# Cross-attention and expert feed-forward on one core: first projections reordered, low weight parts on VectorE, first query and key transfers split by part

**Profiler page.** One profiled execution on the slowest core, in us unless ns is written; L12 is line 12 of the kernel. 1 busy time (PEld: TensorE's weight loads), 2 busy tenths in 40 slices (PEclk: granted clock), 3 DMA queues, 4 the chain that ended last, 5 costly groups with the idle time before them and its releaser, 6 DMA issues.

```text
span 1359.0 us, 22678 instructions
## 1 busy us (share of the span) xinstructions
PE 1323.2 (97%) x8882; PEld 760.3 (56%) x8882; DVE 632.4 (47%) x1257; ACT 982.4 (72%) x1145; POOL 286.4 (21%) x286
## 2 busy tenths in 40 slices
PE   4889999999999999999999999999999999999997
PEld 3444344444444444444444443324888888888887
DVE  4353254235326325423532631211657777777773
ACT  3568988888888888888888889998232445555553
POOL 1000011002002001100200200220000467777635
PEclk9999999999999999999999999999999999999999
DMA  6566774488389468558737936832533567777864
GB/s 155 143 136 160 124 158 137 113 132 210 104 127 186 149 105 172 147 110 133 208 103 130 184 118 80 154 128 87 178 124 124 180 174 187 195 187 187 195 124 47
DMA packets 119433, 196.85 MB, mean 145 GB/s; under 512 B 22752, under 2 KB 71904, under 8 KB 119328
## 3 DMA queue, kind: packets, MB, share of 16 engines
q1 hardware_dynamic: 99456, 161.44, 50.2%
q0 software_dynamic: 19584, 33.59, 12.5%
q10 hardware_dynamic: 288, 0.39, 0.2%
HBM read 118.99 MB, written 61.83 MB: 133 GB/s over the span
## 4 chain that ended last, share of the span: by engine, by line
PE 89%; ACT 5%; DVE 2%; issue 1%; SPq 1%; DMA 1%; POOL 0%; POOLq 0%; DVEq 0%; ACTq 0%
PE acc L1438 25%; PE score L1477 19%; PE score L1414 18%; PE score L1495 9%; PE misc L1322 6%; PE misc L1335 6%; ACT probs L742 5%; PE misc L1358 2%; PE misc L1343 2%; SPq L478 1%; PE misc L1350 1%; PE misc L1373 0%; POOL out L698 0%; DMA keys<-key_parts 0%; DMA xn<-x 0%
## 5 line engine op out<-in xcount | busy, mean ns | idle before, releaser
L742 ACT ACTIVATE probs<-score 128x1024 f32<-128x1024 f32 (+1 forms) x832 | 788.7, 1041 | 132.3 <-PE score L1414 126.2
L1438 PE MATMUL acc<-probs,values 128*32 128x512 f32 (+1 forms) x3328 | 412.5, 600 | 1.4 <-ACT probs L742 0.4
L1414 PE MATMUL score<-queries,keys 48*128 48x512 f32 (+1 forms) x1664 | 311.9, 449 | 3.6 <-DMA keys<-key_parts 2.6
L1414 PEld LDWEIGHTS score<-queries,keys 48*128 48x128 f32 (+1 forms) x1664 | 126.9, 180 | 260.5 <-ACT probs L742 200.2
L1438 PEld LDWEIGHTS acc<-probs,values 128*32 128x32 f32 (+1 forms) x3328 | 81.2, 109 | 181.2 <-issue 134.3
L625 POOL DMA_DIRECT2D ctx_raw<-ctx_t x32 | 23.4, 732 | 684.5 <-DVE ctx_lo L854 683.6
L752 ACT ACTIVATE gelu<-score 128x512 f32<-128x512 f32 (+1 forms) x100 | 57.3, 581 | 95.8 <-PE score L1477 94.1
L685 POOL DMA_INDIRECT gathered<-norm_scr,gather_row x64 | 81.3, 1270 | 202.6 <-DVE gather_row L1132 186.8
L1477 PE MATMUL score<-tok_hi,gu_hi 128*128 128x512 f32 (+1 forms) x400 | 120.8, 383 | 0.0
L1477 PE MATMUL score<-tok_lo,gu_hi 128*128 128x512 f32 (+1 forms) x400 | 120.1, 382 | 0.0
L1477 PE MATMUL score<-tok_hi,gu_lo 128*128 128x512 f32 (+1 forms) x400 | 120.1, 381 | 0.0
(11 more groups left out here) (185 smaller groups left out, 1440.9 us busy)
## 6 DMA issues: line engine op xcount, KB each, us to landing
keys<-key_scr SPq DMA_DIRECT2D x180, 200.2 KB, 9.3
key_scr<-key_parts SPq DMA_DIRECT2D x45, 512.0 KB, 5.2
gu_raw<-w_gu SPq DMA_DIRECT2D x17, 1024.0 KB
ctx_raw<-ctx_t POOLq DMA_DIRECT2D x24, 512.0 KB, 4.3
queries<-query_scr SPq DMA_DIRECT2D x180, 64.0 KB, 2.8
d_raw<-w_d SPq DMA_DIRECT2D x17, 512.0 KB
query_scr<-query_parts SPq DMA_DIRECT2D x15, 512.0 KB, 4.8
norm<-xn SPq DMA_DIRECT2D x224, 32.0 KB
```

The source lines that it names most:

```text
L742: act.activation(probs[0:rows, n % RING, 2 * pair:2 * pair + 2, :], score[k % 3][0:rows, :, :], ACT.Sigmoid, scale=SCALE).then_inc(probs_d ...
L1414: mm = pe.matmul(score[k % 3][0:rows, g, :], keys[quarter % KEY_RING][of, pair, P * st:P * st + rows], queries[half][of, e, pair, :], star ...
L1438: mm = pe.matmul(acc[32 * c:32 * (c + 1), :], values[b % 2][0:rows, st, half, c, :], probs[0:rows, n % RING, c, :], start=(st == 0), stop= ...
```

**Starting point.**

| what | value |
| --- | --- |
| time, median of 3 runs | 1366.72 us (1365.53 to 1369.01) |
| the profiled execution's own time | 1360.84 us |
| its span | 1359.0 us |
| busy, TensorE matmul (PE) | 1323.2 us, 97% |
| busy, ScalarE (ACT) | 982.4 us, 72% |
| busy, VectorE (DVE) | 632.4 us, 47% |
| busy, GpSimd (POOL) | 286.4 us, 21% |
| the chain that ended last, by engine | PE 89%, ACT 5%, DVE 2% |
| first scores on TensorE begin | 29.86 us |

**Computes.**

```python
def _L0_xattn_ref(query, key, value, Wq, Wk, Wv, Wo):      # 8 batches, query 512 rows, key = value = ctx, 1601 rows, E = 256
    B, L, E = query.shape
    H, D = (NUM_HEADS, HEAD_DIM)                            # 16 heads of 16
    scale = D ** (-0.5)
    q = (query @ Wq.T).reshape(B, L, H, D) * scale
    k = (key @ Wk.T).reshape(B, -1, H, D)
    v = (value @ Wv.T).reshape(B, -1, H, D)
    scores = jax.nn.sigmoid(jnp.einsum('blhd,bshd->bhls', q, k))
    o = jnp.einsum('bhls,bshd->blhd', scores, v).reshape(B, L, E)
    return o @ Wo.T
...
x = x + _L0_xattn_ref(_layernorm(x, axis=-1), ctx_1024, ctx_1024, ...)
x = x + _L0_ffn_ref(_layernorm(x, axis=-1), ...)            # 16 experts of 64 tokens for each batch, and a shared one
```

**Modification.** VectorE takes over the subtraction that gives the low parts of the query and key weights from GpSimd. ScalarE makes the high part of the value weights as well, and norms only two of the four row tiles; VectorE norms the other two. The three parts of the first K and Q products are issued one by one: the first K part (high weights by high context) ahead of the transposes, the others after them. The first V product no longer waits for the copies of the query parts, and its low weights are made ahead of the low query part. The transfers of the high parts of the first keys and queries are issued without waiting for the low parts, those of the queries from the queues of GpSimd and ScalarE, those of the keys from SyncE's.

```diff
--- before.py
+++ after.py
@@ -309,11 +309,11 @@
         w_split = sem("w_split")
         gates_in = sem("gates_in")
         w_first_hi = sem("w_first_hi")
-        w_first_lo = sem("w_first_lo")
         ctx_first_hi = sem("ctx_first_hi")
         ln_first = sem("ln_first")
         first_hi = sem("first_hi")
         first_queries_in = sem("first_queries_in")
+        first_copies_in = sem("first_copies_in")
         mask_step = sem("mask_step")
         ctx_in = [sem(f"ctx_in{i}") for i in range(2)]
         ctx_split = sem("ctx_split")
@@ -374,6 +374,8 @@
         W2 = (w_hi, w_lo)
 
         PRODUCTS = ((0, 0), (0, 1), (1, 0))
+
+        FIRST_PRODUCTS = ((0, 0), (1, 0), (0, 1))
         STORE = 32
 
         x_rows = x.rearrange("(b t p) d -> b p t d", b=B, p=P)
@@ -384,7 +386,7 @@
         @block.sync
         def _(sp):
             sp.dma_start(xn[:], x_rows[0]).then_inc(x_in, 16)
-            for w in (WQ, WK, WV, WO):
+            for w in (WK, WQ, WV, WO):
                 sp.dma_start(w_raw[:, w], w_attn[w].rearrange("(k p) d -> p k d", p=P)
                              ).then_inc(attn_w_in[w], 16)
             sp.dma_start(gate[:, :, 0:E], gate_t.rearrange("(k p) e -> p k e", p=P)).then_inc(gate_in, 16)
@@ -470,19 +472,22 @@
                     sp.dma_start(logits_t[E * b:E * (b + 1), P * t:P * (t + 1)], of[TURN * t:TURN * t + E, :]
                                  ).then_inc(gates_in, 16)
 
-            def place_keys(quarter, kc, arrived):
+            def place_keys(quarter, kc, arrived, parts=(0, 1)):
                 s0, n, _ = chunk_of(kc)
                 e, buf = quarter % 2, KEY_ORDER.index(("K", 0, 0, kc)) % 2
                 for j, part in enumerate(KEY_PART):
-                    for g in range(2):
+                    for g in range(2 if part in parts else 0):
                         sp.dma_start(
                             keys[quarter][stack_rows(j, g), :, s0:s0 + n].bitcast(F32),
                             key_parts[buf][scratch_rows(e, g), part, 0:n].bitcast(F32)
                             ).then_inc(arrived, 16)
 
             def first_keys(kc):
+                if kc == 0:
+                    sp.wait_ge(first_hi, COUNT["K", 0, 0, kc])
+                    place_keys(0, kc, first_keys_in[kc], (0,))
                 sp.wait_ge(misc_copied, COUNT["K", 0, 0, kc])
-                place_keys(0, kc, first_keys_in[kc])
+                place_keys(0, kc, first_keys_in[kc], (0, 1) if kc else (1,))
                 if kc == 0:
                     sp.wait_ge(misc_copied, COUNT["Q", 0, 0])
                     for j, part in enumerate(QUERY_PART):
@@ -634,12 +639,16 @@
             pool.wait_ge(const_ready, 1)
             pool.affine_select(out=ident[:], in_=ident[:], compare_op=ALU.not_equal, fill=1.0, base=0,
                                pattern=[[-1, P]], channel_multiplier=1).then_inc(const_ready, 1)
-            for i, w in enumerate((WQ, WK)):
-                pool.wait_ge(w_first_hi, i + 1)
-                pool.tensor_tensor(w_lo[:, w], w_raw[:, w], w_hi[:, w].bitcast(F32), ALU.subtract
-                                   ).then_inc(w_first_lo, 1)
-            for kc in range(1, NCH):
-                load_ctx(0, kc)
+            pool.wait_ge(w_first_hi, 3)
+            load_ctx(0, 1)
+            load_ctx(0, 2)
+
+            pool.wait_ge(first_hi, COUNT["Q", 0, 0])
+            for g in range(2):
+                pool.dma_start(queries[0][ROWS * g:ROWS * g + HD, 0, :, :].bitcast(F32),
+                               query_parts[0][2 * HD * g:2 * HD * (g + 1), 0, :].bitcast(F32)
+                               ).then_inc(first_copies_in, 16)
+            load_ctx(0, 3)
             def place_norm(b):
 
                 pool.wait_ge(post_stored, STORE * (b + 1))
@@ -712,22 +721,28 @@
         def _(act):
             act.wait_ge(const_ready, 2)
             act.activation(rs_mean[:, 0:1], part_iota[:].bitcast(F32), ACT.Sigmoid).then_inc(ln_first, 1)
-            for i, w in enumerate((WQ, WK)):
+            def weight_hi(w):
                 act.wait_ge(attn_w_in[w], 16)
                 act.activation(w_hi[:, w], w_raw[:, w], ACT.Copy).then_inc(w_first_hi, 1)
+
+            weight_hi(WK)
             act.wait_ge(ctx_in[0], 16)
             act.activation(ctx_hi[:], ctx_raw[0][:], ACT.Copy).then_inc(ctx_first_hi, 1)
+            weight_hi(WQ)
+            weight_hi(WV)
             act.wait_ge(ln_first, 2)
-            for t in range(TT):
+            for t in range(2):
                 last = act.activation(xn[:, t, :], xn[:, t, :], ACT.Identity, bias=rs_mean[:, t:t + 1],
                                       scale=rs[:, t:t + 1])
-            last.then_inc(xn_ready, 1)
+            last.then_inc(ln_first, 1)
             for task, hi in zip(FIRST, (nt_hi[:, 0, :], nt_hi[:, 1, :], key_parts[0][:, 0, :],
                                         query_parts[0][:, 0, :])):
                 act.wait_ge(misc_full, COUNT[task])
                 act.activation(hi, first_bank[task], ACT.Copy).then_inc(first_hi, 1)
-            act.wait_ge(misc_copied, COUNT["Q", 0, 0])
-            for j, part in enumerate(QUERY_PART):
+            act.wait_ge(first_hi, COUNT["Q", 0, 0])
+            for j, part in ((1, 0), (2, 1)):
+                if part:
+                    act.wait_ge(misc_copied, COUNT["Q", 0, 0])
                 for g in range(2):
                     act.dma_start(queries[0][ROWS * g + HD * j:ROWS * g + HD * (j + 1), 0, :, :].bitcast(F32),
                                   query_parts[0][2 * HD * g:2 * HD * (g + 1), part, :].bitcast(F32)
@@ -834,10 +849,15 @@
             s = Count()
             ln = Count()
 
+            def weight_lo(w):
+                dve.wait_ge(w_first_hi, (WK, WQ, WV).index(w) + 1)
+                dve.tensor_tensor(w_lo[:, w], w_raw[:, w], w_hi[:, w].bitcast(F32), ALU.subtract
+                                  ).then_inc(w_split, 1)
+
             def split_weight(w):
                 dve.wait_ge(attn_w_in[w], 16)
                 dve.tensor_copy(w_hi[:, w], w_raw[:, w]).then_inc(w_split, 1)
-                dve.wait_ge(w_split, 2 * (WV, WO).index(w) + 1)
+                dve.wait_ge(w_split, 4)
                 dve.tensor_tensor(w_lo[:, w], w_raw[:, w], w_hi[:, w].bitcast(F32), ALU.subtract
                                   ).then_inc(w_split, 1)
 
@@ -894,7 +914,8 @@
             def query_chunk(task):
                 _, b, half = task
                 if (b, half) == (1, 0):
-                    dve.wait_ge(first_queries_in, STACK_DMAS)
+                    dve.wait_ge(first_queries_in, STACK_DMAS - 32)
+                    dve.wait_ge(first_copies_in, 32)
                     dve.wait_ge(queries_in[0], STACK_DMAS)
                 else:
                     wait_past(dve, query_written[half], 16 * (b - 1 + half))
@@ -1031,10 +1052,17 @@
             dve.wait_ge(ln_first, 1)
             dve.scalar_tensor_tensor(out=rs_mean[:], in0=mv[:, :, 0], scalar=-1.0, in1=rs[:],
                                      op0=ALU.mult, op1=ALU.mult).then_inc(ln_first, 1)
+            for t in range(2, TT):
+                last = dve.tensor_scalar(xn[:, t, :], xn[:, t, :], mv[:, t, 0:1], rs[:, t:t + 1],
+                                         ALU.subtract, ALU.mult)
+            last.then_inc(xn_ready, 1)
+            weight_lo(WK)
             split_ctx(0, 0)
-            for task in FIRST:
+            weight_lo(WQ)
+            for task in FIRST[:3]:
                 copy_out(task)
-            split_weight(WV)
+            weight_lo(WV)
+            copy_out(FIRST[3])
             for task in BEFORE[len(FIRST):]:
                 copy_out(task)
 
@@ -1377,8 +1405,9 @@
             def product(task):
                 kind, b = task[:2]
                 bank = first_bank.get(task, misc)
-                if task not in FIRST:
-                    wait_past(pe, misc_copied, COUNT[task] - 1)
+
+                if task not in BEFORE[:len(FIRST) + 1]:
+                    pe.wait_ge(misc_copied, COUNT[task] - 1)
                 if kind == "K":
                     mm = key_product(task, bank)
                 elif kind == "V":
@@ -1418,7 +1447,8 @@
 
             def wait_queries(b, half, e):
                 if (b, half, e) == (0, 0, 0):
-                    pe.wait_ge(first_queries_in, STACK_DMAS)
+                    pe.wait_ge(first_queries_in, STACK_DMAS - 32)
+                    pe.wait_ge(first_copies_in, 32)
                 elif half == 0:
                     pe.wait_ge(queries_in[0], 2 * STACK_DMAS * b + STACK_DMAS)
                 else:
@@ -1440,14 +1470,35 @@
                 mm.then_inc(quad_done, 1)
 
 
+            def first_part(bank, w, of, j):
+                a, c = FIRST_PRODUCTS[j]
+                for k in range(KC):
+                    mm = pe.matmul(bank, W2[a][:, w, k, 0:P], of[c][:, k, :],
+                                   start=(j == 0 and k == 0), stop=(j == 2 and k == KC - 1))
+                return mm
+
+
```

(23 more changed lines are left out.)

**After the run.** Change in run time: -0.31%.

The changed kernel took 1360.48 us (median of 16 runs, 1354.97 to 1362.55), the kernel before 1365.07 us beside it (16 runs, 1359.69 to 1369.01). The ratio is 0.9969 with a 95% interval of 0.9959 to 0.9979: faster by 0.31%, which is 4.2 us of 1365.07.

What follows compares the result with a forecast made beforehand. The prologue was taken as bound by a serial chain from row norm to first scores, not throughput. Terms gave 5.1 us, less 0.7 for transfers, net 4.4: 1366.7 - 4.4 = 1362.3 us, range 1359.0 to 1365.8.

Steps and rivals of the forecast that it cites:

- the 0.3% that the forecast named as its bound: Whole kernel: the bound between faster and no change; faster was given 0.53, no change 0.40, slower 0.07.
- The gain comes back at the end nearly whole: After the prologue: TensorE has no idle time from 120 us on, so the chain's gain shifts everything behind it.
- The first V product without its wait: Prologue, TensorE: V no longer waits for VectorE's low query part and split of the value weights; 2.47 us idle saved.
- without its slow pace: Prologue, first V product: running at the faster pace, estimated at 1.24 us of the 5.1 us.
- Half of the norm on VectorE: Prologue, row norm: half of 2.07 us moves to VectorE beside ScalarE, gaining about 1.0 us.
- One part of the K product ahead of the transposes: Prologue, TensorE: one third of K, 0.85 of 2.56 us, moves into idle time; 0.4 us counted.
- The deduction of 0.7 us for the transfers: SyncE's last six of eighteen transfers can't move the full 5.1 us, and the next keys reuse their buffer; 0.7 us off.
- The loads of ctx and weights start as before: Prologue loads: context and weight loads keep their start times; no gain or loss counted.
- The strongest way to the slower side: Transfers land later on shared DMA engines, norm delayed, first scores gain nothing, buffer wait adds 2 us: 1369 us; slower 0.07.

**Why the forecast of 1362.3 us was right, and which of its steps missed.**

The main cause of the 4.2 us is that the serial prologue ahead of the first scores got shorter, above all because the first V product no longer waits for VectorE. The prologue has two branches that both must end before the first scores: on TensorE the K, Q and V products and the keys of the other heads, and beside it the transfers that place the query and key parts. The change makes the products end 5.2 us earlier (the last of them is cast at 24.80 us and not at 29.96). The last query transfer of ScalarE's queue, issued 3.4 us earlier (21.2 and not 24.6 us), landed at 26.7 us, 2.1 us earlier at most, so that the first scores came 3.1 us earlier. The earlier start passes to the start of quarter 1, the point at which the main loop turns to the second set of keys, and behind that nothing changes: over eight profiled kernels the own time less that start was 1288.0 to 1288.2 us, or up to 1.5 us more where TensorE was slow there.

For the whole gain both branches have to move. With the value part alone on the kernel before (the high part of the value weights made by ScalarE, their low part ahead of the low query part, and the first V product without its wait), the products ended 3.9 us earlier, but the scores waited 1.95 us for the queries, and the time was 1364.01 us beside 1363.38, a ratio of 1.0003 (0.9989 to 1.0016), a gain of 1.5 us at most. With the wait of the first V product and the old order of its low weights put back into the changed kernel it took 1362.52 us, a ratio of 0.9989 (0.9975 to 1.0002), where the whole change has 0.9969 (0.9959 to 0.9979). The two intervals just overlap, but none of those twelve executions took less than 1360.89 us, and ten of the changed kernel's sixteen did. So the V product's start carries some 2.7 of the 4.2 us, and alone it gives at most 1.5.

That the time came out near the forecast is in part luck. The forecast counted 4.4 us off 1366.72 us, a median of three executions; over sixteen the kernel before took 1365.07, and the changed one 1360.48, which is 1.8 us below the forecast time. The gain of 0.31% has an interval of 0.21 to 0.41%, on both sides of the 0.3% that the forecast named as its bound. And two steps erred in opposite directions, as told below.

Point by point:

- "The gain comes back at the end nearly whole": right for the median, but not in each execution. Between 120 and 1340 us TensorE is idle for only 2.1 us, as long in both profiles, and all of a gain at quarter 1 does reach the end. Between the first scores and quarter 1, however, stands a race that the forecast did not see. GpSimd's load of 512 KB of context goes out next to the last of twelve small key transfers: in each of the six traces without a held load, 7.0 us behind the first of SyncE's twelve issues. In four of them these took 7.54 us, and the load came second; in two, one issue ran longer, and the load came first. Where the load was issued 0.24 and 0.44 us ahead of the last one, that one took 4.15 and 4.17 us to land; where it came 0.05 to 0.07 us behind or was held back, 1.72 to 1.81 us. The profiled execution of the changed kernel lost this race and the one before won it, so both start quarter 1 at 72.71 us. With the load held until the keys were in, the changed kernel took 1356.79 us and the kernel before 1360.87: faster by 3.4 and 2.3 us, and still 4.1 us apart, though measured on two chips. So the race costs both kernels time, and the change's gain is not made by it.
- The first V product without its wait, 2.47 us, and without its slow pace, 1.24 us (what the 5.1 us hold besides 1.0, 0.4 and 2.47; an estimate from the 2.94 and 1.70 us of the two V products): right. No run shows the 1.24 us by themselves; in their place the traces show that this product, from its start to its copy, took 2.97 us before, where the granted clock was 0.53 and 0.62 (22 to 24 and 24 to 26 us), and 1.57 us in the changed kernel, where it was 1.00 (18 to 22 us). It started at 18.36 us, where the Q product ended, and its copy began at 19.93 instead of 25.05 us, 5.1 us earlier, the very sum that was forecast for this branch. From the Q product's copy to this one took 1.4 us and not 5.4, 4.0 us less where these two terms promised 3.7. Putting the wait and the old order of the low value weights back brought 2.1 us of idle time, and the slow pace soon after (a granted clock of 0.51 from 20 to 24 us).
- Half of the norm on VectorE, 1.0 us: the size was right in the pair of profiles (0.73 us at the transposes, 13.21 to 12.48), the reason only in part. The norm's scale was ready 1.75 us earlier (its last step at 9.04 and not 10.79 us), because GpSimd's subtractions no longer hold up VectorE (two of its small steps had taken 0.80 and 1.28 us beside them, and take 0.17 us without), and the forecast had no term for that. This could not be used in the profiled execution, as ScalarE comes to the norm only after the high parts of the context, which landed at 9.28 us, and of two weights. Where the context landed earlier the transposes began at 10.84 to 11.55 us. With the subtractions given back to GpSimd the ratio was 0.9969 again (0.9952 to 0.9985, six executions), so no worth of their move could be measured, and one of more than 2.2 us is out.
- One part of the K product ahead of the transposes, 0.4 us: right within the trace. The Q product's copy began 1.1 us earlier, of which the transposes explain 0.7 us. The term was not tried alone, and the time of TensorE's step to the faster pace moved by more than that from one execution to the next (3 to almost 6 us after the start of the transposes).
- The deduction of 0.7 us for the transfers: too small in the profiled execution, and on the wrong transfer first. The forecast had 5.1 us at the first scores and took the 0.7 us off for the eighteen key and query transfers that SyncE issues; measured were 3.1 us at the first scores. The first to stop TensorE was the last query transfer on ScalarE's queue, issued at 21.2 and landed at 26.7 us: 1.95 us of idle time, and the next K product then took 2.87 us instead of 1.65 (with the transfers as before, the same idle time was followed by a K product of 1.65 us, so this second loss is not bound to the first). The buffer wait on SyncE's transfers is real too, and stood next in line: with the transfers as before, VectorE waited for it until 31.41 us. The last key issue of quarter 1 came 2.4 us earlier in this pair of profiles. That the medians differ by 4.2 us against a forecast of 4.4 means that in other executions something made up for these losses. The norm's part, larger than forecast where the context lands early, is the likely one: the transposes began up to 2.4 us earlier there, and without a collision quarter 1 started at 67.73 to 70.25 us with the new prologue and at 72.71 with the old. It was not isolated.
- "The loads of ctx and weights start as before": not so. The key weights now come first, and GpSimd's load of the second context chunk went out at 11.71 us and not at 10.09. Nothing hung on it in the profile: VectorE turned to that chunk at 26.13 us without a wait.
- High parts sent alone, on three queues: the forecast gave it no term of its own, and rightly. With all transfers as before the kernel took 1360.55 us, a ratio of 0.9972 (0.9962 to 0.9982) against 0.9969. Sent alone, they took 1 us off the way from the low query part to the first scores (6.4 to 6.8 us instead of 7.7 to 7.8), which the total doesn't show. They started earlier but landed in a median of 5.1 us and not 3.4 on ScalarE's queue, while the profile has the DMA engines full either way: a share (1 is all sixteen busy, as it counts them) of 1.12 and 1.03 in the two stretches from 22 to 26 us with three queues, 1.14 and 1.05 with the transfers as before. So a third issuing queue left the DMA share where it was, and the first scores at 26.7 us beside 26.5.
- The strongest way to the slower side, earlier transfers that gain nothing at the first scores and a buffer wait of 2 us more: it didn't come. The first scores were earlier in every profile with any part of the change, by 1.5 to 6.6 us.

What stays open: the value part is needed for most of the gain and doesn't make it alone, and neither the split transfers nor the relief of GpSimd showed itself as its missing partner. That leaves the K part ahead of the transposes, the norm on two engines and the new order of loads and high parts; they weren't tried one by one. How often each kernel loses the race at quarter 1 is also not counted, as only one execution of each has a trace. By the times, the changed kernel may lose it in most executions: with the load held all five took 1357.49 us or less, without it only three of sixteen did.

**What to carry to other kernels.**

When a serial prologue feeds a saturated loop, find the first point behind it from which the rest is constant, and judge every edit by the time of that point; list all branches that end there, because shortening one alone can be worth nothing. Where a kernel's times spread by several microseconds, look for two transfers issued within some tenths of a microsecond of each other, a large one and one that an engine waits for: here one wait on a semaphore, which puts the large one behind, gave 2.3 to 3.4 us beside the 4.2 us of the whole change. And look at the matmuls behind a gap on TensorE: they may run slow as well, as six of them did here behind 1.95 us of idle time (2.87 and not 1.65 us), though in another execution the same gap had no such price.

**What the runs showed of the hardware.**

- Where a load of 512 KB was issued 0.24 or 0.44 us ahead of a key transfer of 8.2 KB, the latter took 4.15 us (value part put back) or 4.17 us (changed kernel) to land; where the load came 0.05 to 0.07 us behind it or was held back, 1.72 to 1.81 us (the other six traces).
- Two of VectorE's steps on 4 elements for each partition took 0.80 and 1.28 us beside GpSimd subtractions of 1.26 and 1.28 us in the kernel before, and 0.17 us without one. They ended when the subtraction did, at 7.46 and 10.16 us beside its 7.43 and 10.15, so that 1.28 us for 4 elements is the length of the neighbour's instruction. Not every step was held up: the means and variances of the norm (BATCH_NORM_AGGREGATE) ran through in 0.38 us beside the first subtraction, as long as without it. From the timeline of the kernel before:

```profile
6.17 1.26 POOL L639 TENSOR_TENSOR w_lo<-values,w_hi 128x512 fp32r<-128x512 f32 x1 [3.22 <-ACT w_hi L717]
6.24 0.38 DVE L910 BATCH_NORM_AGGREGATE mv<-bn 128x2 f32<-128x6 f32 x4
6.66 0.80 DVE L912 TENSOR_SCALAR var<-mv 128x4 f32<-128x4 f32 x1
...
8.87 1.28 POOL L639 TENSOR_TENSOR w_lo<-values,w_hi 128x512 fp32r<-128x512 f32 x1 [1.44 <-ACT w_hi L717]
8.88 1.28 DVE L927 SCALAR_TENSOR_TENSOR rs<-rs_c,rs 128x4 f32<-128x4 f32 x1
```

- In the kernel before, in the changed one and in the one with the value part put back, idle times of TensorE of 1.95 to 2.5 us were followed within 2 us by stretches with a granted clock of 0.50 to 0.62. How long they lasted varied much: about 4 us in the changed kernel, some 20 us with the value part put back. Such a gap was neither enough nor needed: with the transfers as before, TensorE kept a granted clock of 1.00 behind 1.95 us of idle time until it had stood for another 1.97 us, up to 32.9 us, and with the load held the clock fell to 0.50 by 28 us, though no idle time since the first scores had been above 0.81 us. TensorE's step to the faster pace (two matmuls of 128x512 took 1.05 us ahead of it and 0.61 to 0.63 us behind it, both at a granted clock of 1.00) came between 3 us (load held) and almost 6 us (changed kernel) after the start of the transposes, with the same matmuls in the same order.
